# Normalized rows of the attention stage written by ScalarE instead of VectorE, with their roots one step sooner

**Profile.** The page is one execution under the profiler, slowest core; times in us unless marked ns, Lnnn a source line. Parts: engine busy times, 40 slices in busy tenths (PEclk is TensorE's granted clock), DMA queues, the critical chain, the costliest instruction groups (busy, mean ns, idle before and its releaser), DMA issues.

```text
span 774.4 us, 19574 instructions
## 1 busy us (share of the span) xinstructions
PE 656.8 (85%) x5996; PEld 601.2 (78%) x5997; DVE 496.8 (64%) x1607; ACT 380.3 (49%) x798; POOL 299.9 (39%) x339
## 2 busy tenths in 40 slices
PE   0533999999999997999898797496889999999992
PEld 0522999999999996677676676374889999999992
DVE  3677667575333784788889878976486483333474
ACT  3554485643333434565757665263455653333330
POOL 1034661767753434800000000276137627753331
PEclk9999999999999999999999899599799999999996
DMA  9922866768887893100000000011668768887895
GB/s 307 381 104 69 251 190 209 227 202 256 260 256 239 250 317 97 56 2 1 3 2 1 2 2 1 12 52 49 198 205 263 233 208 255 264 255 240 281 322 171
DMA packets 120677, 129.51 MB, mean 167 GB/s; under 512 B 33552, under 2 KB 76688, under 8 KB 120464
## 3 DMA queue, kind: packets, MB, share of 16 engines
q1 hardware_dynamic: 99408, 103.62, 44.4%
q0 software_dynamic: 8704, 17.97, 6.4%
q10 hardware_dynamic: 12480, 6.87, 3.0%
HBM read 98.77 MB, written 29.64 MB: 166 GB/s over the span
## 4 chain that ended last, share of the span: by engine, by line
issue 30%; PE 16%; POOL 8%; DMA 2%; DVE 1%; SPq 0%; POOLq 0%; ACTq 0%; DVEq 0%
PE score_banks L1651 8%; PE bank L1666 5%; POOL slot_rows L586 4%; POOL y_rows L602 4%; PE bank L1651 2%; DMA Y<-y_rows 1%; PE score_banks L1639 1%; DMA y_rows<-ys,back 0%; DMA slot_rows<-n,slot 0%; DMA back<-slot_rows 0%; DVE bn L921 0%; PE bank L1565 0%; PE bank L1579 0%; DVE shared L1260 0%; DVE ys L1274 0%
## 5 line engine op out<-in xcount | busy, mean ns | idle before, releaser
L1651 PE MATMUL score_banks<-xsT,wst 128*128 128x128 f32 x1728 | 219.6, 278 | 0.0
L1651 PEld LDWEIGHTS score_banks<-xsT,wst 128*128 128x128 f32 x1728 | 208.0, 195 | 0.0
L602 POOL DMA_INDIRECT y_rows<-ys,back x144 | 143.0, 993 | 151.4 <-DVE ys L1274 127.2
L1666 PE MATMUL bank<-wd,shared 128*128 x1152 | 152.8, 276 | 5.5 <-DVE ys L1274 5.5
L746 ACT ACTIVATE xsT<-score_banks,cols 128x128 f32<-128x128 f32 x144 | 65.7, 456 | 185.3 <-PE score_banks L1639 182.6
L1666 PEld LDWEIGHTS bank<-wd,shared 128*128 128x128 f32 x1152 | 140.2, 192 | 6.6 <-issue 6.6
L586 POOL DMA_INDIRECT slot_rows<-n,slot x128 | 124.5, 973 | 40.5 <-issue 30.5
L753 ACT ACTIVATE shared<-score_banks 128x512 f32<-128x512 f32 x144 | 85.9, 596 | 54.1 <-PE score_banks L1651 54.0
L572 POOL COPY n<-ids 128x4 int32<-128x4 int32 (+1 forms) x28 | 5.6, 200 | 267.3 <-DVE slot L1154 196.8
L1260 DVE TENSOR_TENSOR shared<-shared,bank 128x512 f32<-128x512 f32 x72 | 49.4, 687 | 70.6 <-PE bank L1651 61.2
L1260 DVE TENSOR_TENSOR shared<-shared,score_banks 128x512 f32<-128x512 f32 x72 | 49.3, 685 | 65.6 <-PE score_banks L1651 50.0
(11 more groups left out here) (199 smaller groups left out, 943.4 us busy)
## 6 DMA issues: line engine op xcount, KB each, us to landing
wst<-in_wg SPq DMA_DIRECT2D x144, 256.0 KB
wst<-in_wu SPq DMA_DIRECT2D x144, 256.0 KB
slot_rows<-Y SPq DMA_DIRECT2D x18, 520.0 KB, 9.4
xs<-slot_rows SPq DMA_DIRECT2D x144, 64.0 KB
Y<-y_rows ACTq DMA_DIRECT2D x22, 256.0 KB, 5.4
Y<-y_rows SPq DMA_DIRECT2D x10, 256.0 KB, 3.4
back<-slot_rows SPq DMA_DIRECT2D x144, 1.0 KB
y_rows<-ys,back POOLq DMA_INDIRECT x144
```

Source lines behind the costliest of these rows:

```text
L602: pool.indirect_dma_start(y_rows, bass.IndirectOffsetOnAxis(back[:, n, 1:2].bitcast(I32), 0), ys[:, n % RING, :], None).then_inc(s_back[(b ...
L1651: mm = pe.matmul(bank[1 + 2 * m + k2][:, c * P:(c + 1) * P], wst[:, w4, m, c * P:(c + 1) * P], xsT[:, k2, :], start=True, stop=True)
L1666: mm = pe.matmul(bank[5][:, 0:C], hidT[:, 1 - k2, c * P:(c + 1) * P], wd[:, bass.ds(at + c * P, C)], start=(c == 0), stop=(c == CH - 1))
```

**Starting point.**

| what | value |
|---|---|
| time, median of 3 runs | 783.9 us (779.76 to 784.71) |
| the profiled execution | 776.22 us, span 774.4 us |
| attention steps in the trace | from about 302 to 545 us |
| TensorE, whole span | 656.8 us busy (85%) |
| VectorE, whole span | 496.8 us busy (64%) |
| ScalarE, whole span | 380.3 us busy (49%) |
| from 400 to 420 us | TensorE 18.74, VectorE 17.71, ScalarE 12.39 us busy of 20 |
| granted TensorE clock, 400 to 420 and 440 to 460 us | 1.00 and 0.83 |

**Computes.**

```python
x = xq                                    # (2, 2048, 128)
x = x + 0.5 * ffn(layernorm(x), ...)      # h = n + ln1(n) @ attn_w.T; t = ln2(h); top-2 experts on t
x = x + attn(layernorm(x), ...)           # mixes each row with the one before it, then r, k, v, g
x = x + 0.5 * ffn(layernorm(x), ...)

def layernorm(x, eps=1e-5):
    m, v = x.mean(-1, keepdims=True), x.var(-1, keepdims=True)
    return (x - m) / sqrt(v + eps)

# attention, per head, chunk of T = 128 tokens, state s
att = (r @ k.T) * w_mat
out = att @ v + (r @ s) * wb
s   = ws * s + (k * wk).T @ v
y   = (groupnorm(out / 8) * ln_w + ln_b) * silu(g)   # then @ W_o.T
```

**Patch.** The attention's rows `xn` are written by ScalarE at the end of step n for step n + 3 (before: by VectorE at the start of step n for step n + 2), as scale times row plus bias. The first-norm rows `n1` of the fronts in the attention stage are written by ScalarE in the same way, ahead of the `H` rows. VectorE works out the biases, minus the mean times the reciprocal root. The statistics and roots of the second sequence's rows are in steps 4, 6, 8 and 10 instead of 5, 7, 9 and 11. The fronts outside the attention stage are as before.

```diff
-STATS = {5: 0, 7: 1, 9: 2, 11: 3}
+STATS = {4: 0, 6: 1, 8: 2, 10: 3}
...
 FRONT = {4: (2, 0), 6: (2, 1), 8: (2, 2), 9: (2, 3), 11: (3, 0), 13: (3, 1)}
...
+            def attn_rows(n):
+
+                act.wait_ge(s_ash, 1 if n < NQ else 2 + (n - NQ) * AG // GROUP)
+                if n >= 1:
+                    act.wait_ge(s_xnp, n)
+                for a in range(AG):
+                    t = n * AG + a
+                    ins = act.activation(xn[:, a, :], X[:, t, :], ACT.Identity, bias=ashift[:, t:t + 1],
+                                         scale=arstd[:, t:t + 1])
+                ins.then_inc(s_xn, 1)
+
+            def n1_rows(m, turn):
+
+                act.wait_ge(s_shift1, turn + 1)
+                act.wait_ge(s_n1p, m - 1)
+                t0 = RUNS[m // G][1] * T + m % G * GROUP
+                for t in range(GROUP):
+                    ins = act.activation(n1[:, m % 2, t, :], X[:, t0 + t, :], ACT.Identity,
+                                         bias=shift1[:, m % 2, t:t + 1], scale=rstd[:, m % 2, 1, t:t + 1])
+                ins.then_inc(s_n1, 1)
...
                         act.activation(gT[:, q], bank[6][:, AT:2 * AT], ACT.Silu).then_inc(s_vg, 1)
                     if n in ROUTE:
                         top_exp(ROUTE[n])
+                    if n + 3 < NA:
+                        attn_rows(n + 3)
                     if front is not None:
+                        n1_rows(front, sorted(FRONT).index(n))
                         h_out(front)
                         n1_out(front, bank[5], n2T)
                     if n in STATS:
                         g = STATS[n]
                         roots_of(1 + g, T + g * GROUP, T + (g + 1) * GROUP)
 
+                attn_rows(0)
                 attention_steps(step)
...
+            def norm_shifts(run, s):
...
+                link.step(dve.reciprocal(rstd[:, par], root[:, par]))
+                link.wait()
+                dve.scalar_tensor_tensor(shift[:, par], mv[:, par, :, 0], -1.0, rstd[:, par, 0, :],
+                                         ALU.mult, ALU.mult)
+                dve.scalar_tensor_tensor(shift1[:, par], mv[:, par, :, 0], -1.0, rstd[:, par, 1, :],
+                                         ALU.mult, ALU.mult).then_inc(s_shift1, 1)
...
                         attn_rstd(0, 0, T)
-                        normalize(0)
...
-                    if ahead and n >= -1:
-                        normalize(n + 2)
...
-                        norm_apply(front // G, front % G)
+                        norm_shifts(front // G, front % G)
```

More of the change, by code:

```diff
@@ L332, in macaron @@
         arstd = sb("arstd", [P, HALVES * T])
+        ashift = sb("ashift", [P, HALVES * T])
+        shift1 = sb("shift1", [P, 2, GROUP])
         xn = sb("xn", [P, AG, C])
@@ L401, in macaron @@
         s_aroot = sem("attn_roots")
+        s_ash = sem("attn_shifts_ready")
+        s_shift1 = sem("n1_shifts_ready")
         s_xn = sem("xn_ready")
@@ L947, in norm_apply @@
                 ins.then_inc(s_n1, 1)
+            def norm_shifts(run, s):
+                n = run * G + s
+                par = n % 2
+                dve.wait_ge(s_root, n + 1)
+                if n >= 2:
+                    dve.wait_ge(s_hn, n - 1)
+                link.step(dve.reciprocal(rstd[:, par], root[:, par]))
[4 more added lines that the diff above has]
+                                         ALU.mult, ALU.mult).then_inc(s_shift1, 1)
             def add_proj(run, s, src=None):
@@ L1349, in attn_variances @@
                 dve.tensor_scalar(amv[:, t0:t1, 1], amv[:, t0:t1, 1], EPS, None, ALU.add).then_inc(s_avar, 1)
[L1351 to L1359, removed]
             def centre_values():
@@ L1382, in attn_rstd @@
                 link.wait()
+                dve.scalar_tensor_tensor(ashift[:, t0:t1], amv[:, t0:t1, 0], -1.0, arstd[:, t0:t1], ALU.mult, ALU.mult
+                                         ).then_inc(s_ash, 1)
             def attention():
```

**Outcome.** The edit cost 1.6% of the run time.

The changed kernel took 792.5 us (median of 4 runs, 790.42 to 796.92) where the kernel before took 784.3 us beside it (779.76 to 785.95, 4 runs): a ratio of 1.0156 for this comparison, 95% interval 1.0112 to 1.0199, or 12.2 us of 784.3. The two profiled executions are further apart, 776.22 and 792.99 us (spans 774.4 and 791.1 us); they show where time goes, and not how much the change costs.

What follows compares the result with a forecast made beforehand. Engines work in order, and in front steps ScalarE's rows after the gate delay transposes and scores. Terms +6.4, +3.4 and -0.8 gave +9, the clock +1 to +3 more: 795 us, range 786 to 804.

Steps and rivals of the forecast that it cites:

- Plain steps: Attention steps without front or roots: two rows fill ScalarE's 0.37 us idle, square about 0.5 us later, about nothing gained or lost.
- Three steps with front and roots: Steps 4, 6 and 8, where front and roots now fall together: some 3 us lost plus 1.1, three times 4.0.
- Steps 9 and 11: Front steps that lose their roots: twice 2.9 us back; fronts 9, 11 and 13 add 3.4 us.
- Roots in steps without a front: Light root steps go from two to one, their share of VectorE's 3.8 us of waits below 1 us each: -0.8.
- The clock costs 1 to 3 us: Stalls of TensorE also lower its clock for some microseconds: +1 to +3 us more.
- The sum: All attention-stage terms: +9 us, then +1 to +3 for the clock, giving about 795 us.
- three fronts: Fronts 9, 11 and 13: ScalarE's added rows make transposes and scores about 1.1 us later each, adding 3.4 us.
- The way to the other side: VectorE paces steps; its 11 and 7 us come back in good part: about 776. Faster by over 1%: 0.10; within 1%: 0.22.

**Why the prediction was right, and where its terms were off.**

**The main cause.** In a step with a front, what ScalarE does between the attention's gate and the next step's square is one unbroken row of work, and TensorE and VectorE wait at its end. (A front is the part of the second mixture layer that is woven into steps 4, 6, 8, 9, 11 and 13.) The change put two attention rows (0.77 us) and four first-norm rows (1.65 us) into that row, except that step 13 got no attention rows, and in three of the six fronts a table load and root (1.5 us) as well. Steps 4, 6 and 8 became 4.0, 5.2 and 5.2 us longer and kept that length to 0.01 us when TensorE's waits were filled with matmuls nobody reads and its clock stayed full. With the first-norm rows alone put back on VectorE the same three steps were each 1.68 us shorter, the time of those rows. Steps 1 to 12 took 178.3 us before and 190.2 us after; with the waits filled, 186.4. So in the profiled executions about 8 of 12 us are ScalarE's queue and about 4 are TensorE's clock after the waits that this queue makes (steps 12 and 13, whose long wait wasn't filled, kept their low clock). The 8 us are borne out by three steps of equal length in two kernels; the 4 us hang on one step of one execution each. The page "TensorE: Matmul & The Clock Gate" of the Trainium skill, section "What's actually happening", says that the clock follows how busy TensorE has been; the filled waits agree, with a granted clock of 1.00 in the place of 0.76 in step 9.

**Plain steps, those without front and roots, gain and lose nothing.** Right. Steps 2 and 3 took 11.43 us before, 11.43 and 11.42 after. ScalarE's slack before the square swallowed the two rows, and the 0.6 us taken off VectorE turned into waiting: its idle time ahead of the first mask rose from 0.88 to 1.39 us.

**Three steps with front and roots cost about 4.0 us each**, 2.9 for the roots and 1.1 for the front. Right in mechanism, and close: 4.0, 5.2 and 5.2. The 2.9 held: with the roots alone moved, steps 4, 6 and 8 grew by 2.74, 2.90 and 2.90 us. (The lines it was read from give 2.05 us, 441.15 less 439.10; to the next mask's start at 442.17 it is 3.07.) The front's part came to 1.26, 2.28 and 2.28 us on top. In the dearer two ScalarE ends its gate well behind VectorE's mask (in step 6 at 399.85, where VectorE went on at 397.98 us; in step 4 at 369.30 and 368.49).

**Steps 9 and 11 give back 2.9 us each for their lost roots, less 1.1 for the front.** This term missed. They went from 18.13 to 19.76 and from 15.78 to 15.42 us, +1.6 and -0.4 where -1.8 each was forecast. The lost roots gave back what was said: step 11 took 12.83 us with the roots alone moved, 2.95 less. What was mis-sized is the front: from there to the changed kernel step 11 grew by 2.59 us, not 1.1, at a granted clock of 1.00 in both. The windows of step 11, with the roots alone moved and in the changed kernel:
```profile
466.54:479.37 12.83, 12.32 (x136) 9.38 (x135) 11.35 (x35) 9.07 (x24) 0.00 (x0) 1.00 0.00 1
471.89:487.31 15.42, 12.61 (x140) 9.74 (x139) 9.87 (x29) 11.65 (x31) 0.00 (x0) 1.00 0.01 2
```
The new rows take 2.4 us (0.77 and 1.65). The forecast took 1.4 of them as hidden, since in the front that it read, step 9, ScalarE had stood 1.41 us between gate and `H` rows. In step 4 that wait was 0.65 us, and in steps 6, 8, 11 and 13 there was none. ScalarE at the end of step 6 before the change:
```profile
394.65 0.38 ACT L864 ACTIVATE gT<-bank 128x256 f32<-128x256 f32 x1
394.93 1.64 ACT L677 ACTIVATE H<-X,shift,rstd 128x128 f32<-128x128 f32 x4
```
Step 9 has a second reason: it ran at a granted clock of 0.76. With the waits filled it took 15.49 us, 2.6 us less than before the change.

**Roots in steps without a front cost below 1 us each.** Mis-sized. Steps 5 and 7 got 2.1 and 1.9 us shorter when theirs went, and with roots put into steps 2 and 3 these took 12.79 us for 11.42, 1.4 us each. The forecast priced VectorE's wait alone; the statistics ahead of it, 0.86, 0.38 and 0.17 us on VectorE, lie in the step as well. Their sum is 1.41 us; that they are the cause is argued, and no run moved them alone. ScalarE's part is a table load of 1.28 us and a root of 0.20. The page "ScalarE: Activation LUTs" of the Trainium skill, "What ACT_TABLE_LOAD costs", states about 1283 ns for the load and about 1380 ns more for a drain, the emptying of the engine, at each switch. The trace agrees on the load; the drain does not show in this row, where the load begins 0.01 us after the activation ahead of it ends.

**The clock costs 1 to 3 us.** Right in kind, a little low: 3.8 us over steps 1 to 12, by the profile with TensorE's waits filled. The forecast didn't see that its cost depends on where it falls: nearly all of the 3.8 us is step 9.

**The sum.** 795 us forecast, 792.5 measured, a rise of 11 against 12.2 by the ratio and 8.2 by the medians. (Three times 4.0 less twice 2.9 is 6.2 and three fronts are 3.3, where 6.4 and 3.4 were written; the sum of 9 stands.) It is nearer than its terms, and that is luck: the missed gain in steps 9 and 11 (about 5 us) and the dearer steps 4, 6 and 8 (2.4 us) pull one way; the gain in steps 5, 7 and 10, put at 0.8 us and measured at 4.4, pulls the other. The way to the other side, that VectorE sets the pace and the 18 us of rows taken from it come back, is not what the traces show: VectorE's busy time fell by 15.8 us, its waits for scores and for the statistics' roots rose by 27.2 us, and its wait for the group norm's roots fell by 10.1.

**What stays open.** The parts seem not to add: first-norm rows alone on ScalarE cost some 9 us (1.0115), attention rows and sooner roots without them some 9 us (1.0119), all together 12.2 us (1.0156), but the intervals don't settle it. Where the clock is low differs between these runs; what that does to the length was shown for steps 4 to 9 and not for step 12, which varied between 27.44 and 34.23 us over all runs. Why the clock came back sooner in one step than in another is open too: in the changed kernel TensorE stood 2.71 us in step 6 and again in step 8, and the clock was then at 0.51 from 402.3 to 405.4 us, but at 0.50 from 433.6 to 443.2 us, well into step 9. So the 4 us of step 9 may not be there in every execution. That the whole time of the run with filled waits is below the changed kernel's can't be told from the measured intervals.

**What to carry to other kernels.**

Before work is moved from a busy engine to one with idle time, find out where in the step that idle time lies: here ScalarE was busy for 12.4 of 20 us and still had no gap where the rows were put in four of six fronts, while VectorE, at 17.7 of 20, had written them with TensorE waiting at most 0.3 us for them. When one engine's row of work is what several others wait for, price each new instruction in it at its full duration, and price separately the clock that TensorE loses in the longer wait. Judge an experiment by the lengths of its steps as well as by its time: two runs here, with the first-norm rows put back on VectorE and with the attention rows moved into ScalarE's wait, saved in one step just what they should and lost about as much, or more, in the next.

**What was not expected of the hardware.**

- The granted clock fell after short waits. With the attention rows moved ahead of ScalarE's wait for the projections of value and gate, TensorE stood 0.61 and then 1.18 us ahead of the scores of step 5, which took 2.09 us in the place of 1.14. The granted clock was 1.00 from 364 to 368 us and 0.50 from 371 to 380 us, that is at the lower level (1.2 GHz):
```profile
368.16 1.08 PE L1742 MATMUL bank<-shared,vz 128*32 128x128 f32 x32 [0.61 <-DVE shared L1428]
370.42 0.79 PE L1591 MATMUL bank<-consts,n 128*128 128x128 f32 x4 [1.18 <-ACT n L812]
371.14 2.09 PE L1719 MATMUL score_banks<-rx,kT 32*128 32x512 f32 x8
```
- A low clock costs nothing or 3 us by where it falls: nothing in step 4 of the changed kernel (16.44 us at 0.90, and 16.44 us at 1.00 with the waits filled), 3.1 us in step 5 (12.55 us at 1.00, 15.66 us at 0.79).
- Moving a wait of TensorE from ahead of the scores to behind them made the kernel 12 us slower with the same number of instructions, 19602 (ratio 1.0308 against 1.0156). At the end of step 4 the waits went from 1.94 us ahead of the transposes and 1.09 ahead of the square's averages to 0.87 and 3.57 us, and step 5, whose projections then ran at the lower clock, took 15.32 us for 12.55.
- Useless matmuls in TensorE's waits went with a shorter step 9: 15.49 us at a granted clock of 1.00, for 19.76 us at 0.76. The whole time did not fall clearly (ratio 1.0138 against 1.0156).
